# One scan over two joined batch rows, a second gate directly behind the first, and a last group without bias products

**Profile.** How to read it: one execution, slowest core, us unless ns; L and a number is a source line. 1 busy time by engine, 2 the same in 40 slices (tenths; PEclk the granted TensorE clock), 3 DMA queues, 4 the chain that set the end, 5 groups by cost and what they waited for, 6 DMA issues and landing times.

```text
span 145.9 us, 2739 instructions
## 1 busy us (share of the span) xinstructions
PE 118.3 (81%) x1038; PEld 100.5 (69%) x1038; DVE 117.3 (80%) x167; ACT 100.3 (69%) x133; POOL 32.7 (22%) x48
## 2 busy tenths in 40 slices
PE   0655699586999699969987998789969989999910
PEld 0444467475978687959766977787859778879800
DVE  0499988699999999999999999999999999310000
ACT  4447991799986998599869886997599852441110
POOL 7870000330303330403050304030302040004040
PEclk9999999999999999999999999999999999999995
DMA  3999910089999999996999689999781888102002
GB/s 98 328 405 420 420 67 0 0 157 185 189 326 210 194 314 313 234 320 229 163 175 354 211 180 270 364 360 182 130 251 64 145 147 261 60 4 23 6 0 29
DMA packets 10247, 28.40 MB, mean 195 GB/s; under 512 B 1064, under 2 KB 3954, under 8 KB 10226
## 3 DMA queue, kind: packets, MB, share of 16 engines
q0 software_dynamic: 3328, 9.21, 37.3%
q1 hardware_dynamic: 6832, 18.88, 34.3%
q10 hardware_dynamic: 66, 0.04, 0.1%
HBM read 10.52 MB, written 9.44 MB: 137 GB/s over the span
## 4 chain that ended last, share of the span: by engine, by line
DVE 46%; PE 37%; ACT 6%; DMA 4%; issue 2%; POOL 1%; SPq 1%; POOLq 0%; DVEq 0%
DVE sums L558 29%; PE ps_y L311 12%; PE ps_h L305 11%; DVE third L577 7%; DMA x_sb<-in_x_dram 4%; DVE spikes L597 4%; PE ps_x L242 4%; DVE pick L627 3%; PE ps_s L278 2%; PE ps_y L314 2%; ACT rates L413 2%; PE ps_m L254 2%; ACT spikes_t L438 1%; PE ps_m L293 1%; POOL out_dram L762 1%
## 5 line engine op out<-in xcount | busy, mean ns | idle before, releaser
L558 DVE TENSOR_TENSOR_SCAN sums<-rates,v_scan 128x512 f32<-128x512 f32 x64 | 79.4, 1266 | 1.6 <-ACT rates L413 1.6
L311 PE MATMUL ps_y<-w_sb,hid 128*128 128x256 f32 x144 | 37.7, 414 | 0.0
L413 ACT ACTIVATE rates<-ps_x 128x1024 f32<-128x1024 f32 x32 | 31.0, 1024 | 4.8 <-PE ps_x L242 4.8
L311 PEld LDWEIGHTS ps_y<-w_sb,hid 128*128 128x128 f32 x144 | 27.9, 204 | 6.9 <-issue 3.3
L305 PE MATMUL ps_h<-slot_in,w_sb 128*128 128x128 f32 x256 | 31.9, 278 | 0.1
L305 PEld LDWEIGHTS ps_h<-slot_in,w_sb 128*128 128x128 f32 x256 | 30.5, 192 | 1.5
L762 POOL DMA_INDIRECT out_dram<-rows_out,row x8 | 14.2, 1779 | 52.2 <-issue 27.9
L242 PE MATMUL ps_x<-ident,x_sb 128*128 128x128 f32 x128 | 20.6, 312 | 3.4 <-DMA x_sb<-in_x_dram 2.3
L794 POOL DMA_DIRECT2D x_sb<-resting x8 | 10.1, 1320 | 55.3 <-PE ps_x L242 37.5
L242 PEld LDWEIGHTS ps_x<-ident,x_sb 128*128 128x128 f32 x128 | 16.8, 161 | 5.4 <-DMA x_sb<-in_x_dram 3.1
L577 DVE TENSOR_TENSOR third<-sums,rates 128x1024 f32<-128x1024 f32 x16 | 19.3, 1204 | 0.0
(11 more groups left out here) (70 smaller groups left out, 71.8 us busy)
## 6 DMA issues: line engine op xcount, KB each, us to landing
x_sb<-resting POOLq DMA_DIRECT2D x8, 1024.0 KB, 10.3
out_dram<-x_sb SPq DMA_DIRECT2D x16, 512.0 KB, 8.2
x_sb<-in_x_dram SPq DMA_DIRECT2D x15, 512.0 KB, 9.1
w_sb<-in_L_ffn_W_dram SPq DMA_DIRECT2D x2, 1024.0 KB, 9.8
x_sb<-in_x_dram SPq DMA_DIRECT2D x2, 256.0 KB, 3.5
out_dram<-rows_out,row POOLq DMA_INDIRECT x8, 7.0
cond_sb<-in_cond_dram ACTq DMA_DIRECT2D x1, 32.0 KB, 1.8
b_sb<-in_L_ffn_b_dram ACTq DMA_DIRECT2D x1, 4.0 KB
```

The costliest lines, as they stand in the source:

```text
L311: return nc.tensor.matmul(ps_y[:], hid[:, i], w2_sb[:, i], start=False, stop=(i == IK - 1))
L413: nc.scalar.activation(rates[:, k % 2, half, q * PB:(q + 1) * PB].rearrange("p b (m t) c -> p (b m) t c", t=PTILES), ps_x[n % 2][:].rearra ...
L558: nc.vector.tensor_tensor_scan(out=sums[:, k % 2, half, b].rearrange("p s c -> p (s c)"), data0=r, data1=r, initial=v0_scan[:, half, bass. ...
```

**Old kernel.**

| What | Before |
|---|---|
| median of three runs | 146.82 us (146.34 to 147.57) |
| the profiled execution's own time | 147.58 us |
| its span in the trace | 145.9 us |
| TensorE matmul (PE) busy | 118.3 us, 81% |
| VectorE (DVE) busy | 117.3 us, 80% |
| ScalarE (ACT) busy | 100.3 us, 69% |
| GpSimd (POOL) busy | 32.7 us, 22% |
| chain that ended last, by engine | DVE 46%, PE 37%, ACT 6%, DMA 4% |
| its largest lines | DVE scan 29%, PE outer product 12%, PE inner product 11% |
| mean granted TensorE clock | 0.985 |

**Computes.**

```
rates = relu(x) * 0.001
for each token:                     # scan over the 256 tokens of a row
    for _ in range(4):
        voltage = voltage + rate
        spikes  = floor(voltage)
        voltage = voltage - spikes
s = all_spikes / 0.001
h = relu(s @ W1 + b1)               # 256 -> 1024
out = x + h @ W2 + b2               # 1024 -> 256
```

**Modification.**

- `rates` and `sums` are laid out by half group (two batch rows), each row followed by two extra elements. The two rows of a half group and one half of the features become one scan of 1,028 steps: between the rows stand 2^60 and -2^60, which wipe out the running sum, and then 0 and half the second row's start value. ScalarE copies that half value into place for each group; GpSimd sets the constants once.
- On VectorE a group's first third-substep sum moves ahead of `make_place`; the counts of the next group come behind both scans of the first half.
- ScalarE's second gate of a first half is put directly behind the first gate, ahead of `keep_rows` and `keep_slots`.
- TensorE's `weigh` moves from behind inner tile 1 to behind inner tile 5 (in the last iteration that has one, from 5 to 7).
- The last group's spikes are counted and turned half by half. Its net has no bias products: b1 is a bias operand of eight ScalarE activations, one per inner tile, and VectorE adds b2 less the resting output while it takes the result from PSUM.
- GpSimd makes the FP32 identity first.

```diff
-            def scans(g, k, it, lots=range(LOTS)):
-                for n in lots:
...
-                    r = rates[:, k % 2, half, b].rearrange("p s c -> p (s c)")
-                    nc.vector.tensor_tensor_scan(out=sums[:, k % 2, half, b].rearrange("p s c -> p (s c)"),
-                                                 data0=r, data1=r, initial=v0_scan[:, half, bass.ds(g * GB + b, 1)],
+            def chained(tensor, k, q, half):
+                return tensor[:, k % 2, q, half].rearrange("p b s c -> p (b s c)")[:, 0:CHAIN]
+            def scans(g, k, it, chains=range(CHUNKS)):
+                for n in chains:
+                    q, half = divmod(n, HK)
+                    if n == 0:
+                        dve.wait_ge(link_ready, g + 1)
+                    dve.wait_ge(rates_ready, g * CHUNKS + n + 1)
+                    r = chained(rates, k, q, half)
+                    nc.vector.tensor_tensor_scan(out=chained(sums, k, q, half),
+                                                 data0=r, data1=r, initial=v0_scan[:, half, bass.ds(g * GB + q * PB, 1)],
                                                  op0=ALU.add, op1=ALU.add).then_inc(summed, 1)
...
# VectorE, iteration g
                 ahead(g, 2, lambda g, k, it: scans(g, k, it, [0]))
...
-                ahead(g, 2, lambda g, k, it: scans(g, k, it, [1, 2]))
+                ahead(g, 2, lambda g, k, it: scans(g, k, it, [1]))
                 ahead(g, 1, mark_active)
                 ahead(g, 1, count_before)
-                ahead(g, 2, lambda g, k, it: scans(g, k, it, [3]))
+                ahead(g, 2, lambda g, k, it: make_third(g, k, it, 0))
                 ahead(g, 1, make_place)
                 ahead(g, 1, make_pick)
                 ahead(g, 1, count_extra)
-                ahead(g, 2, lambda g, k, it: scans(g, k, it, [4]))
-                ahead(g, 2, lambda g, k, it: make_third(g, k, it, 0))
-                ahead(g, 2, lambda g, k, it: scans(g, k, it, [5, 6]))
+                ahead(g, 2, lambda g, k, it: scans(g, k, it, [2]))
                 ahead(g, 2, lambda g, k, it: join_gates(g, k, it, 0))
-                ahead(g, 2, lambda g, k, it: scans(g, k, it, [7]))
+                ahead(g, 2, lambda g, k, it: scans(g, k, it, [3]))
                 ahead(g, 2, reach_of)
...
# ScalarE
             def make_rates(g, k, it, parts=range(PARTS)):
+                if 0 in parts:
+                    act.wait_ge(v0_halved, 1)
+                    nc.scalar.copy(rates[:, k % 2, :, :, 0, S + LINK - 1, 1],
+                                   v0_half[:, :, g, :, 1].rearrange("p k q -> p q k")).then_inc(link_ready, 1)
...
                 ahead(g, 2, lambda g, k, it: open_full(g, k, it, 0))
+                ahead(g, 2, lambda g, k, it: open_room(g, k, it, 0))
                 keep_rows(g, k, it)
                 if g < GROUPS - 2:
                     ahead(g, 1, keep_slots)
-                ahead(g, 2, lambda g, k, it: open_room(g, k, it, 0))
...
# TensorE, iteration g
-                    if i == (5 if g == GROUPS - 2 else 1):
+                    if i == (IK - 1 if g == GROUPS - 2 else 5):
                         ahead(g, 1, weigh)
...
+                if g == GROUPS - 1:
+                    pe.wait_ge(slot_in_ready, g + 1)
+                    for i in range(IK):
+                        mm = inner_alone(i)
+                        if i % HALF_I == HALF_I - 1:
+                            mm.then_inc(pre_ready, 1)
+                    pe.wait_ge(y_used, g + 1)
+                    for i in range(IK):
+                        pe.wait_ge(hid_ready, g * 2 + i + 1)
+                        mm = outer(i, first=(i == 0))
+                    mm.then_inc(y_ready, 1)
+                    break
...
+                if g == GROUPS - 2:
                     outer_bias()
+                    pe.wait_ge(row_ready, g + 1)
+                    nc.tensor.transpose(ps_b1, b1_sb[:], ident[0:IK, 0:IK]).then_inc(b1_turned, 1)
+                    for i in range(IK):
+                        if i == 3:
+                            ahead(g, 1, count_by_part)
+                            ahead(g, 1, rank)
+                        if i == 5:
+                            ahead(g, 1, fill_slots)
+                        pe.wait_ge(hid_ready, g * 2 + i // HALF_I + 1)
+                        mm = outer(i)
+                    mm.then_inc(y_ready, 1)
+                    continue
...
# VectorE, end of the program
+            nc.vector.tensor_tensor(rows_out[:, 1], ps_y[:], off_rest[:], ALU.add).then_inc(y_used, 1)
```

More of the change, by code:

```diff
@@ L38 @@
 SLOTS = P
+LINK = 2
+CHAIN = PB * (S + LINK) * 2 - LINK * 2
+FLUSH = 2.0 ** 60
 PARTS_K = 96
@@ L60, in ffn_kernel @@
         x_sb = sb("x_sb", [P, RING, TILES, H])
-        rates = sb("rates", [P, 2, HK, GB, S, 2])
-        sums = sb("sums", [P, 2, HK, GB, S, 2])
+        rates = sb("rates", [P, 2, PARTS, HK, PB, S + LINK, 2])
+        sums = sb("sums", [P, 2, PARTS, HK, PB, S + LINK, 2])
         third = sb("third", [P, 2, HK, GB, S])
@@ L86, in ffn_kernel @@
         v0_scan = sb("v0_scan", [P, HK, B])
+        v0_half = sb("v0_half", [P, HK, GROUPS, PARTS, PB])
         w1_sb = sb("w1_sb", [P, HK, I])
@@ L90, in ffn_kernel @@
         bias_rows = sb("bias_rows", [2, H])
+        b1_col = sb("b1_col", [P, IK])
+        b2_rows = sb("b2_rows", [P, H])
+        off_rest = sb("off_rest", [P, H])
         b1_left = sb("b1_left", [IK, 2, P])
@@ L113, in ffn_kernel @@
         one_up = sb("one_up", [P, 1])
-        over = sb("over", [P, 2, HK, GB], FP16)
+        over = sb("over", [P, 2, PARTS, HK, PB], FP16)
         unsure = sb("unsure", [1, 2], I32)
@@ L128, in ffn_kernel @@
         ps_cond = ps_m[:, 304:304 + HK * B].rearrange("p (k b) -> p k b", k=HK)
+        ps_b1 = ps_m[:, 376:376 + IK]
         ps_over = ps_s[0][0:1, 0, 0:2 * LOTS].bitcast(FP32)
@@ L144, in ffn_kernel @@
         b1_step = sem("b1_step")
+        b1_turned = sem("b1_turned")
+        b1_kept = sem("b1_kept")
+        b2_spread = sem("b2_spread")
+        off_made = sem("off_made")
         block_step = sem("block_step")
@@ L151, in ffn_kernel @@
         summed = sem("summed")
+        v0_halved = sem("v0_halved")
+        link_ready = sem("link_ready")
+        links_made = sem("links_made")
         third_ready = sem("third_ready")
@@ L212, in _ @@
             load(3, 3)
+            sp.dma_start(b2_rows[:], b2.rearrange("(a h) -> a h", a=1).to_broadcast([P, H])).then_inc(b2_spread, 16)
             for g in range(GROUPS):
@@ L251, in count, with count_tiles @@
                     pe.wait_ge(row_ready, g)
-                for t in range(TILES):
+                count_tiles(k, range(TILES)).then_inc(counted, 1)
+            def count_tiles(k, tiles):
+                for t in tiles:
                     for half in range(HK):
@@ L255, in count, with count_by_part @@
                                               start=(half == 0), stop=(half == HK - 1))
-                mm.then_inc(counted, 1)
+                return mm
+            def count_by_part(g, k, it):
+                pe.wait_ge(spikes_sure, g + 1)
+                pe.wait_ge(b1_kept, 1)
+                for q in range(PARTS):
+                    pe.wait_ge(spikes_made, g * PARTS + q + 1)
+                    mm = count_tiles(k, range(q * PTILES, (q + 1) * PTILES))
+                    if q == PARTS - 1:
+                        mm.then_inc(counted, 1)
+                    turn_spikes(g, k, it, q)
             def weigh(g, k, it):
@@ L262, in weigh @@
                     pe.wait_ge(spikes_t_ready, g * PARTS)
-                nc.tensor.matmul(ps_over, ones[:, 0:1], over[:, k % 2].rearrange("p k b -> p (k b)"),
+                nc.tensor.matmul(ps_over, ones[:, 0:1], over[:, k % 2].rearrange("p q k b -> p (q k b)"),
                                  start=True, stop=True).then_inc(over_counted, 1)
@@ L308, in inner, with inner_alone, outer, load_more @@
                 return mm
-            def outer(i):
-                return nc.tensor.matmul(ps_y[:], hid[:, i], w2_sb[:, i], start=False, stop=(i == IK - 1))
+            def inner_alone(i):
+                for half in range(HK):
+                    mm = nc.tensor.matmul(ps_h[i // HALF_I][:, i % HALF_I], w1_sb[:, half, i * P:(i + 1) * P],
+                                          slot_in[:, half * SLOTS:(half + 1) * SLOTS], start=(half == 0), stop=(half == HK - 1))
+                return mm
+            def outer(i, first=False):
+                return nc.tensor.matmul(ps_y[:], hid[:, i], w2_sb[:, i], start=first, stop=(i == IK - 1))
             def outer_bias():
                 nc.tensor.matmul(ps_y[:], ones32[0:2], bias_rows[:], start=True, stop=False)
+            def load_more(g):
+                pe.wait_ge(place_step, g * 3 + 3)
+                return nc.tensor.value_load(extra[0:1, g % 2:g % 2 + 1], min_val=0, max_val=TILES)
             def further_rounds(g, n):
@@ L334, in further_rounds @@
                         take(pe, x_next)
```

(114 more changed lines are left out.)

**After the run.** Run time went up by 3.0%.

The changed kernel takes 151.2 us (median of 6 runs, 150.19 to 154.52) beside 147.08 us for the kernel before (6 runs, 145.83 to 149.69). The ratio is 1.0296, with a 95% interval of 1.0241 to 1.035, and leaves out the slow runs of either kernel, of which the changed one had two, at 153.22 and 154.52 us. The changed kernel is slower. The profiled execution took 154.52 us, span 152.5 us, some 3 us above the median, and its mean granted clock is the lowest of the six, so that its stretches at half clock weigh more than in the other executions.

A forecast was written before the change was run, and what follows sets the result against it. Bound by VectorE's scans up to about 108 us, TensorE close behind, then by TensorE alone; 2.2 (joined scans) + 1.9 (later product) + 1.05 (bias products) = 5.1 us saved, giving 141.7 us, between 139.3 and 145.0 us.

The forecast's parts named there:

- a later weighing product: TensorE, behind the sixth inner tile: does 16 of 24 products while it waits 7.1 us in six places; saves 1.9 us.
- The rival: Later product holds VectorE at reading the maximum; up to 2.0 us lost per group, 149.6 us; slower by over 1%: 0.07.
- Joined scans: VectorE: 2.27 us per joined scan of 1,028 steps, 0.07 to 0.15 less than two; 24 on the path save 2.2 us.
- The last group's missing bias products: TensorE, last group: bias products of 0.43 and 0.62 us go, saving 1.05 us.
- The second gate directly behind the first: ScalarE, gates of a first half: should only remove slack; no time counted in the sum.

**Why the prediction was wrong.**

The prediction was 141.7 us and the measured time 151.2 us. Its failed step is the claim that a later weighing product lets TensorE use the time that it waits for VectorE, at no cost elsewhere. With this one place undone in all iterations but the last that has one, and all else of the change kept, the kernel took 145.8 us, with no run above 147.71 us, where the changed kernel had none below 150.19 us: the later product is the main cause of the slower kernel.

**What the step overlooked.** The product does not only wait for VectorE's last scan; others wait for it. From product to count the answer must go through VectorE's reading of the maximum and GpSimd's check of it, and, since VectorE works in order, through a scan and the join of the gates: 3.3 us in the changed kernel. In the kernel before, 24 inner products and 8 transposes, 3.75 us of TensorE work, covered that way, as one loop of its trace shows (start us, length, instruction, idle before):

```profile
78.35 0.17 PE L263 MATMUL ps_s<-over,ones 128*1 128x8 f16 x1 [0.79 <-DVE over L565]
78.44 3.13 PE L305 MATMUL ps_h<-slot_in,w_sb 128*128 128x128 f32 x24
81.41 1.04 PE L242 MATMUL ps_x<-ident,x_sb 128*128 128x128 f32 x8
82.28 0.54 PE L254 MATMUL ps_m<-ones,spikes 128*128 128x1 f16 x16
```

The change left 8 products and 8 transposes, 2.0 us. So TensorE idles 1.2 us or more at each of six counts. The 7.1 us that it waited ahead of the product became 7.7 us ahead of the count, and VectorE, which had not waited for the product before, waited 10.3 us. Of the 1.9 us that the sum counted for this step, VectorE's wait for the rank did shrink, from 1.3 to 0.3 us.

**The rival had the mechanism in part.** The prediction named VectorE's being held at its reading of the maximum as the strongest way to a slower kernel, at 149.6 us, and gave slower a chance of 0.07. The profile of the kernel before would have borne more. In the loop shown, 14.5 us long (its next product starts at 92.88 us), TensorE waits some 0.8 us for the product, and the count comes 3.9 us behind the product although the way through VectorE would need about 2.2 us there (3.3 us less the 1.1 us by which a joined scan is longer). That is 2.5 us to spare, and the change asked for 3.0 us: the 1.1 us of the scan and 1.9 us of 16 products moved behind the count. By this estimate the loop takes 15.0 us; at full clock it took 14.2 to 14.8 us, above VectorE's 13.96 us of work but no longer than before. So the longer way took back what the joined scan gains, and the 2.0 us in each of six groups that the rival priced did not come as such: the three loops in which the clock fell lost 2.5 to 3.0 us each. That its time lies near the measured one is in part luck. With the reading moved behind the join, VectorE's wait fell to 0.3 us and the kernel still took 151.4 us: TensorE's count then waited 8.2 us for GpSimd, 3.6 us of it in one place, where the clock fell and that loop took 19.9 us. What the hold on VectorE costs by itself stays open.

**The clock.** Nothing in the sum allowed for TensorE's clock. In the changed kernel's trace the granted clock falls behind three of the six gaps (behind one of 1.2 us it is 0.76 in the next 3.4 us and 0.55 in the 5.8 us after these). Those three loops took 17.0 to 17.5 us, the other three 14.2 to 14.8 us, and the loops of the kernel before 14.4 to 15.0 us. With nine useless transposes in each gap the trace showed no such fall, the loops took 14.2 to 14.9 us and the median was 147.7 us, with no run above 149.23 us. The Trainium skill's page "TensorE: Matmul & The Clock Gate", section "Part 1: The HAM clock gate", says that the clock depends on how busy TensorE has recently been and has two levels, 1.2 and 2.4 GHz; the trace agrees, 14 outer products taking 3.13 us at full clock and up to 5.73 us behind a gap. The clock's share of the loss over all runs stays open: 147.7 us is 1.7% above the kernel before, with an interval of 0.3 to 3.1%, which overlaps the changed kernel's 2.4 to 3.5%. And the mean clock alone does not order the runs: at the same 0.979 a run of the changed kernel took 151.66 us and one with the product early again 145.52 us.

**The terms that held.** Joined scans were forecast at 2.27 us a step of the chain; the changed kernel's chain shows 2.27 and 2.28 us where nothing waits. VectorE's work in a loop fell from 14.45 to 13.96 us. The Trainium skill's page "DVE: opcode table, instruction layouts, handler registers and perf-mode slots", section "6. Datapath and trigger behaviour", says that this kind of scan runs at half throughput. The trace agrees roughly: (2,350 - 1,266) / 516 = 2.10 ns a step, beside 1.19 ns an element, fixed cost included, in an addition of 1,024 elements (1,217 ns). The last group's missing bias products were put at 1.05 us; from the start of outer products in the iteration ahead to the last product the chain took 15.54 us before (123.64 to 139.18) and 14.46 us after (131.13 to 145.59), 1.08 us less. That stretch also holds the new count by halves, so the match does not show the term alone. Both savings are in the trace and are outweighed.

**The smaller claims.** The second gate directly behind the first was said only to remove slack, and no run changed this order alone. In the loops VectorE never waits for a gate in the changed kernel's trace, but neither did it before. Its three such waits, 2.4 us in all, lie ahead of the loops, at 18 to 33 us (before: one of 0.8 us), and the first loop starts 0.85 us later (the marks of the second group at 35.37 instead of 34.52 us). Even with the product early again the kernel took 145.8 us beside 146.5 us before, with overlapping runs. So these runs do not show that the joined scan and the last group's change make the kernel faster; the span of its traced execution, 143.4 us, was reached by the kernel before as well (143.0 and 143.4 us in two of its seven runs beside it).

**What to carry to other kernels.**

An engine's wait ahead of an instruction does not show that the instruction can move later: look also at who waits for its result, and at which work behind it covers the time until the answer comes back. Where two in-order engines answer each other once per group, add up the closed loop from the instruction to its own next execution, along every path, and compare it with the work of the busiest engine. Shortening that engine's work helps only while its work, and not the loop, is the longer of the two. And before a lost time is put down to a longer path, compare the loops in which the granted clock fell with those in which it did not: here a gap of 1.2 us cost more by the slower products behind it than by its own length.

**What the runs showed of the hardware that was not expected.**

Gaps of only 1.2 us on TensorE, in stretches where it was otherwise busy, were followed by half clock in two loops (17.1 and 17.5 us) and by full clock in three others (14.2 to 14.8 us) of the same execution; the same gap does not always cost the same. And adding about 1.0 us of useless transposes in each of six groups lowered a median, from 151.2 us to 147.7 us in the changed kernel, and from 148.4 us to 147.3 us in the kernel before with only the product moved, though in both pairs the intervals overlap.
